# A 64-row matmul that shares one slot between two windows, made to read all 128 rows

### What does this kernel compute?

```python
h = maximum(layernorm(x), 0)                       # x: [100000, 96]
messages = h[src] @ W + b                          # W: [96, 96]
out = segment_sum(messages, dst, num_segments=N)
deg = clip(segment_sum(ones, dst, N), 1, None)
return x + out / deg[:, None]
```

### Which lines change?

The hit matrix of the shared slot gets a copy for each pair. Its node numbers (`node3`) are kept twice, and in copy a the 64 rows that belong to the other pair are set to 0.5, which equals no target, so the compare writes zeros there. VectorE makes both copies with one instruction, of 300 elements for each partition where it had 150. The last matmul then reads all 128 rows of h and of copy a. Ahead of the loop there are one more iota on GpSimd and two memsets on VectorE.

```diff
+NOWHERE = 0.5
-        node3 = sb("node3", [P, TILES, P - SKIP3])
+        node3 = sb("node3", [P, PAIRS_STEP, TILES, P - SKIP3])
-        hit3 = sb("hit3", [P, RING, TILES, P - SKIP3])
+        hit3 = sb("hit3", [P, RING, PAIRS_STEP, TILES, P - SKIP3])
...
-            pool.iota(node3[:, :, :], [[1, TILES], [TILES, P - SKIP3]], base=WINDOW + TILES * SKIP3,
-                      channel_multiplier=0, allow_small_or_imprecise_dtypes=True).then_inc(c_pool, 1)
+            for a in range(PAIRS_STEP):
+                pool.iota(node3[:, a], [[1, TILES], [TILES, P - SKIP3]], base=WINDOW + TILES * SKIP3,
+                          channel_multiplier=0, allow_small_or_imprecise_dtypes=True).then_inc(c_pool, 1)
...
-            dve.wait_ge(c_pool, 10)
+            dve.wait_ge(c_pool, 11)
+            for a in range(PAIRS_STEP):
+                link(dve.memset(node3[(1 - a) * HALF:(2 - a) * HALF, a], NOWHERE))
+            settle()
...
-                    compare(hit3[:, r], node3[:, :, :], r, SHARED)
+                    compare(hit3[:, r], node3[:, :, :, :], r, SHARED)
...
-            pe.wait_ge(c_pool, 12)
+            pe.wait_ge(c_pool, 13)
...
-                    mine = slice(a * HALF, (a + 1) * HALF)
...
-                    pe.matmul(Z[:, :, SKIP3:], h[mine, r, GT + SHARED, :], hit3[mine, r],
+                    pe.matmul(Z[:, :, SKIP3:], h[:, r, GT + SHARED, :], hit3[:, r, a],
                               start=False, stop=True).then_inc(z_ready, 1)
```

### What did one profiled run look like?

One profiled execution on the slowest core, in us unless ns is written; L12 is line 12 of the kernel. 1 busy time (PEld: TensorE's weight loads), 2 busy tenths in 40 slices (PEclk: granted clock), 3 DMA queues, 4 the chain that ended last, 5 costly groups with the idle time before them and its releaser, 6 DMA issues.

```text
span 706.6 us, 15443 instructions
## 1 busy us (share of the span) xinstructions
PE 620.7 (88%) x3744; PEld 465.4 (66%) x3744; DVE 647.3 (92%) x2642; ACT 564.3 (80%) x1534; POOL 505.9 (72%) x517
## 2 busy tenths in 40 slices
PE   2000099999999999999999999999999999999997
PEld 2000077777777777777777777777777777777775
DVE  6993779999999999999999999999999999999994
ACT  3000189999999999999999999999999999999985
POOL 6184677777777777777777777777777777777740
PEclk9555589999999999999999999999999999999999
DMA  7013135665555655556555556555555555555551
GB/s 238 5 29 92 31 81 166 173 170 169 151 164 169 173 167 156 162 165 172 170 169 157 155 167 173 166 153 163 167 172 170 167 156 162 164 172 167 155 143 69
DMA packets 89068, 105.41 MB, mean 149 GB/s; under 512 B 13046, under 2 KB 80630, under 8 KB 89050
## 3 DMA queue, kind: packets, MB, share of 16 engines
q1 hardware_dynamic: 72630, 79.11, 36.9%
q0 software_dynamic: 16000, 24.90, 15.3%
q10 hardware_dynamic: 420, 1.21, 0.5%
HBM read 64.35 MB, written 40.81 MB: 149 GB/s over the span
## 4 chain that ended last, share of the span: by engine, by line
PE 87%; DVE 7%; DMA 2%; POOL 1%; issue 1%; ACT 0%; SPq 0%; DVEq 0%; POOLq 0%
PE ps L1082 28%; PE ps L1057 12%; PE ps L1071 12%; PE ps L1063 11%; PE ps L1069 8%; PE ps L1072 8%; PE ps L1064 7%; DVE key L620 2%; DVE found L615 2%; POOL x_far L507 1%; DMA e_src<-in_src_dram 1%; DMA wpairs<-packed,start_i 1%; DMA packed<-pairs,rank_i 0%; DMA x_far<-in_x_dram,src_table 0%; DVE hit L769 0%
## 5 line engine op out<-in xcount | busy, mean ns | idle before, releaser
L507 POOL DMA_INDIRECT x_far<-in_x_dram,src_table x462 | 468.0, 1013 | 147.2 <-issue 140.5
L987 ACT ACTIVATE h<-x_in,ln 128x96 f32<-128x96 f32 x792 | 310.0, 458 | 0.0
L1082 PE MATMUL ps<-Waug,zT 97*128 97x97 f32 x1584 | 226.5, 279 | 0.0
L1082 PEld LDWEIGHTS ps<-Waug,zT 97*128 97x128 f32 x1584 | 206.6, 191 | 26.3 <-issue 23.9
L981 ACT ACTIVATE h<-x_far,ln 128x96 f32<-128x96 f32 x462 | 192.0, 458 | 2.5 <-DVE ln L794 2.5
L824 DVE SCALAR_TENSOR_TENSOR y<-ps,recip,x_in 128x96 f32<-128x96 f32 x792 | 189.4, 307 | 0.2
L769 DVE TENSOR_SCALAR hit<-node,far_n 128x360 f32<-128x360 f32 (+3 forms) x462 | 179.2, 412 | 0.1
L961 ACT ACTIVATE zT<-ps 97x384 f32<-97x384 f32 x198 | 95.9, 484 | 60.0 <-PE ps L1064 46.4
L1057 PE MATMUL ps<-ident,h 128*97 128x128 f32 x792 | 131.1, 274 | 9.7 <-ACT h L987 9.7
L566 DVE BATCH_NORM_STATS2 stats<-x_in 128x6 f32<-128x192 f32 x396 | 110.4, 348 | 0.0
L1071 PE MATMUL ps<-hit,h 128*97 128x384 f32 x264 | 106.7, 486 | 0.0
(11 more groups left out here) (123 smaller groups left out, 306.8 us busy)
## 6 DMA issues: line engine op xcount, KB each, us to landing
x_in<-in_x_dram SPq DMA_DIRECT2D x132, 288.0 KB
out_dram<-y SPq DMA_DIRECT2D x132, 288.0 KB, 3.3
x_far<-in_x_dram,src_table POOLq DMA_INDIRECT x462
packed<-zeros ACTq DMA_DIRECT2D x3, 394.7 KB
e_dst<-in_dst_dram SPq DMA_DIRECT2D x1, 525.0 KB, 4.7
e_src<-in_src_dram SPq DMA_DIRECT2D x1, 525.0 KB, 5.6
packed<-pairs,rank_i POOLq DMA_INDIRECT x12, 3.2
wpairs<-packed,start_i POOLq DMA_INDIRECT x6, 4.5
```

The costliest lines, as they stand in the source:

```text
L507: pool.indirect_dma_start(out=x_far[:, r, t, :], out_offset=None, in_=x, in_offset=bass.IndirectOffsetOnAxis(ap=src_table[:, s, t:t + 1], ...
L987: done = act.activation(h[:, r, k, 0:D], x_in[:, r, w, t * D:t * D + D], ACT.Relu, bias=L[:, 2, k:k + 1], scale=L[:, 1, k:k + 1])
L1082: last = pe.matmul(ps[:, 4 + w, t * A:(t + 1) * A], zT[:, w, t * P:(t + 1) * P], Waug[:, :], start=True, stop=True)
```

### What were the times without the change?

| | |
|---|---|
| time, median of 3 | 709.03 us |
| profiled execution | 708.48 us, its span 706.6 us |
| busy over the span | PE 88%, weight load 66%, VectorE 92%, ScalarE 80%, GpSimd 72% |
| chain that ended last | PE 87%, VectorE 7%, DMA 2% |
| weight loads of L1072 (64 rows) | 264, busy 32.0 us; the loader idle 75.4 us just before them |
| weight loads of L1064 (128 rows) | 264, busy 43.5 us; 0.6 us of the idle time before them was issue |
| granted TensorE clock | near full in the loop; 0.943 as the mean of the span |

### What was predicted before the run?

The prediction took TensorE to bound the loop at 9.26 us a step, then VectorE at 9.02: 0.24 us over 66 steps is 16 us, minus 1 and 0.5, so 14.5 us less: 694.5 us, range 689 to 701 us.

### What happened to the run time?

Run time went down by 2.6%.

The changed kernel takes 691.15 us (median of 6 runs, 687.01 to 694.28) against 709.02 us for the kernel before (median of 6 runs): 17.9 us less. The ratio of the runs is 0.974, 95% interval 0.9707 to 0.9774. The profiled execution took 687.01 us, its span 685.3 us. It is the fastest of the six: the other five, of which there is no trace, took 690.21 to 694.28 us. It also had a granted TensorE clock of 0.996 as the mean of its span, where those five had 0.938 to 0.942.

What follows compares the result with a forecast made beforehand.

Steps and rivals of the forecast that it cites:

- The reading of TensorE's excess: Loop's two 64-row matmuls and products behind: weight loads blocked by row-range changes, 0.37 us twice a step; TensorE 9.26 to 8.5.
- The rival: Last matmul's place in the order causes the waits; TensorE keeps 9.26 us, total 710 us; within 0.2% had chance 0.04.
- The compare's own price: VectorE's compare in the loop, 150 to 300 elements: 50 to 150 ns more, 80 taken.
- VectorE comes next: Loop's next limit after TensorE: VectorE at 8.94 + 0.08 = 9.02 us a step, 0.24 us under the old one.

### Why was the prediction right, and where a step of it failed?

**What caused the 17.9 us.** The kernel was bound by TensorE, and the two 64-row matmuls of a step of the loop, with the products with W behind them, took 2 x (0.16 + 0.20) = 0.72 us more than the same work with 128 rows. The change removed all of that: 0.42 to 0.26 us and 0.84 to 0.64 us in the chain of waits. Putting 64 rows back for one pair brought exactly that pair's 0.42 and 0.84 back while the other pair kept 0.26 and 0.64, and putting them back for both, with the longer compare left in, gave the old time (709.89 us, against 709.34 for the kernel before beside it). The step fell by 0.37 us only, from 9.25 to 8.88, because it was stopped by GpSimd's gathers, the seven indirect loads of far rows in each step, and their collisions with VectorE's compares, in which each makes the other longer.

**The reading of TensorE's excess held.** The prediction put it down to weight loads that cannot run under earlier matmuls when the row range changes between 64 and 128, and foresaw 0.25 us for the last matmul and a step of about 8.5 us for TensorE. The matmul measured 0.26 us, its first weight load began 0.32 us ahead of it, while that of the 64-row matmul had begun no earlier than the matmul itself, after 0.57 us of idle time; and with VectorE's compares taken out single steps were as short as 8.52 us. The Trainium skill, "TensorEngine Tiling (Array Packing)", section "Tiling Modes", says under "Key Properties" that a change of tiling mode, not just of the tile, drains TensorE, and lists 64 rows as one such mode under "Available Configurations". The traces agree in that both the matmul with 64 rows and the 97-row product behind it paid, 0.16 and 0.20 us, while a 97-row product behind a 128-row matmul took 0.64 us wherever it stood.

**The rival failed.** It was that the excess comes from the last matmul's place in the order, and the kernel takes 710 us. The place did not change and the excess went.

**The compare's own price held.** The prediction took 80 ns for the 150 more elements of VectorE's compare; with TensorE still setting the step it cost 77 ns (288 to 365). In the changed kernel it took 465 ns; with one gather a step taken out there it was back at 363, so the 100 ns more came of collisions.

**The step that failed: "VectorE comes next" at 8.94 + 0.08 = 9.02 us.** Two things were wrong in it. First, the 8.94 us busy of VectorE were not all work. With one gather fewer on the kernel before, the compare of 480 elements took 457 ns on average in place of 549, twice a step, and VectorE waited for TensorE instead; so it had some 0.5 us a step to spare and not 0.32. Second, the next limit was GpSimd, which the sum did not hold at all. Its busy share of 72% hid it, because the 0.305 us ahead of each gather count as idle and a step holds seven of them: with gathers of 0.945 us, which is what they took when nothing stretched them, 7 x (0.945 + 0.305) is 8.75 us already, and 8.88 with the gathers stretched. Taking one gather out of the changed kernel gave 672.2 us, 19 us less, with VectorE busy without a gap at 8.64 us a step, which is below the 8.75; taking it out of the kernel before gave 708.9, nothing; making VectorE's compare short again gave 694.3, no gain, with VectorE waiting for far rows in every third or fourth step; and taking all compares out gave 675.7 with a step of 8.76 us, the bare gathers.

**Why the total still came within the range.** The step gave 0.37 us and not 0.24, so 60 steps (5 to 65) brought 21.4 us in the two traces: 555.1 us before, 533.7 after. The first five steps ran 1.8 us later than before, and the end was shorter by as much. The median is 4 us above the traced run, so that 17.9 us are left, against 14.5 forecast. That the limit overlooked, at 8.75 to 8.88 us, lay so near to the 9.02 us foreseen for the wrong engine was luck: by the same sum, an estimate, gathers a tenth longer would ask for 7 x (1.04 + 0.305) = 9.4 us, more than the old step, so that the change would have brought nothing, and the prediction would not have shown it.

**What stays open.** In the regular steps of the changed kernel neither VectorE nor GpSimd waits for a semaphore; they only stretch each other, and which of the two gives the last 0.13 us over 8.75 was not separated. Nor is it known why its runs differ by 7 us, where the first six of the kernel before differed by 2.4. The uneven steps of 8.5 to 10.3 us in the run with the short compare, with waits for far rows, are a likely cause and no more. The granted clock, 0.996 in the fastest run and 0.938 to 0.942 in the others, is not a likely one: four runs of the kernel before with 0.996 to 1.000 took 709.7 to 712.1 us, and those with about 0.943 took 708.2 to 711.9. The two traces differ in it ahead of the loop, from 60 to 80 us, where TensorE was busy for 2.9 of the 20 us in both (1.00 in the changed kernel, 0.50, the lower of the two levels of 1.2 and 2.4 GHz, before); from 120 us on both were at the upper level.

### What carries over to other kernels?

In this kernel, bound by TensorE, a matmul of 64 rows between matmuls of 128 was not cheaper but dearer (0.42 us against 0.26, and 0.20 more behind it): look for weight loads that idle before such a matmul, and see whether zeros in the unused rows cost less elsewhere. Before saying which engine comes next, take for each engine the duration of an instruction that nothing stretches, the shortest or the median and not the mean, add the gap ahead of it, and multiply by the number in a step; the mean would give the step itself (9.24 of 9.25 us for the gathers before the change). A busy share leaves out fixed gaps such as the 0.305 us ahead of each gather, and holds stalls that are no work. A test for the next limit is to take a piece of that engine's work away in both kernels, before and after.

### What did the runs show of the hardware?

VectorE's compares and GpSimd's gathers stretch each other. A gather takes 0.94 us alone and up to 1.06 us in the steps of the changed kernel (1.50 in the kernel before); with no compares in the loop none took over 0.96 us. The compare of 480 elements takes 459 ns with six gathers a step and 544 with seven, on average, while that of 384 elements went the other way, 458 and 422 ns: which compare is hit depends on where the gathers fall. The Trainium skill, "SBUF — State Buffer", section "Who interferes with whom", says that a tensor_scalar of VectorE in a two-port mode and GpSimd share one pair of ports, which the first to come holds for its whole instruction while the other is blocked. The runs agree in that both sides were stretched, and no gather was once the compares were gone; they do not show how long a lock is held, and none took all gathers away.

That two engines run in step while neither waits for the other was unexpected. Before the change TensorE held the step at 9.25 us, and the gathers, free to run at 8.75, took 7 x (1.015 + 0.305) = 9.24 us all the same: one gather of each step was stretched to about 1.45 us, as this one.

```profile
400.82 1.45 POOL L507 DMA_INDIRECT x_far<-in_x_dram,src_table  x1 [0.30 <-issue]
```

With one gather fewer the same kernel kept its step. So an engine whose instructions fill the step exactly need not be the one that sets it.
